# Layer 3's second products of a graph network, from plain fp32 to high and low parts

## What was changed

Layer 3's second products are taken in high and low parts: three float32r products stand for each fp32 one. W23 is split once, ahead of the graphs. Each finished hidden tile is split into hid_hi (four slots, which lie where the aj rows lie) and hid_lo (in place of hid). In half 0 the high copy is GpSimd's (ScalarE's for the first tile) and the low part VectorE's; in half 1 the high copy is ScalarE's and the low part GpSimd's. Some orders change as well: on PE the aj rows, two turns of attention and the rms row; on ScalarE the covered biases, exps and high copies; on VectorE the next graph's statistics, normalization, attention sums, scores and denominators. diag3 moves into hid, and layer 2's hidden tiles swap halves.

```diff
-        W23 = sb("W23", [P, HT3, D])
+        W23_hi = sb("W23_hi", [P, HT3, D], F32R)
+
+        with ExitStack() as place:
+            W23 = sb("W23", [P, HT3, D], F32, place)
+        W23_lo = sb("W23_lo", [P, HT3, D], F32R)
...
-                for f, hi, lo in ((W12_f, W12_hi, W12_lo), (W13_f, W13_hi, W13_lo)):
+                for f, hi, lo in ((W12_f, W12_hi, W12_lo), (W13_f, W13_hi, W13_lo), (W23, W23_hi, W23_lo)):
...
-    hid = sb("hid", [P, HT3, HALF])
+
+    with ExitStack() as place:
+        hid = sb("hid", [P, HT3, HALF], F32, place)
+    hid_lo = sb("hid_lo", [P, HT3, HALF], F32R)
+
+
+    diag3 = hid[:, 0:2, :].rearrange("p a (k n) -> p (a k) n", n=P)
...
+        hid_hi = sb("hid_hi", [P, 4, HALF], F32R, place)
...
+    def tile_used(eng, b, h, m):
+
+        if m < HT3 - 1:
+            eng.wait_ge(s_hid_used, b * 2 * (HT3 - 1) + h * (HT3 - 1) + m + 1)
+        else:
+            eng.wait_ge(s_out, out_count(b, 3, h, 1))
+
+    def slot_free(eng, b, h, m):
+
+        if h == 1 or m >= 4:
+            tile_used(eng, b, h if m >= 4 else 0, (m + 4) % HT3)
+        elif b < GRAPHS - 1:
+            eng.wait_ge(s_masked, (b + 2) * NT)
...
-            def second_step(b, layer, h, m):
-                W2, count = (W22, HT2) if layer == 2 else (W23, HT3)
+            def second_step2(b, h, m):
                 if m == 0:
                     for j in range(2):
-                        out_free(b, layer, h, j)
-                if layer == 2:
-                    pe.wait_ge(s_relu, b * 2 * HT2 + h * HT2 + m + 1)
-                    src = hid[:, h * HT2 + m, :]
-                else:
-                    pe.wait_ge(s_silu, hid3_count(b, h, m))
-                    src = hid[:, m, :]
+                        out_free(b, 2, h, j)
+                pe.wait_ge(s_relu, b * 2 * HT2 + h * HT2 + m + 1)
+                src = hid[:, relu_slot(h, m), :]
                 for t in HALF_TILES:
                     mm = nc.tensor.matmul(out_bank[t // 2][:, t % 2 * D:(t % 2 + 1) * D], src[:, t * P:(t + 1) * P],
-                                          W2[:, m, :], start=(m == 0 and t % 2 == 0), stop=(m == count - 1 and t % 2 == 1))
-                    if m == count - 1 and t % 2 == 1:
+                                          W22[:, m, :], start=(m == 0 and t % 2 == 0), stop=(m == HT2 - 1 and t % 2 == 1))
+                    if m == HT2 - 1 and t % 2 == 1:
                         mm.then_inc(s_out, 1)
-                if layer == 3 and h == 0 and m < HT3 - 1:
+
+            def second_step3(b, h, m):
+                if m == 0:
+                    for j in range(2):
+                        out_free(b, 3, h, j)
+                pe.wait_ge(s_hid_lo[h], b * HT3 + m + 1)
+                hi, lo = hid_hi[:, m % 4, :], hid_lo[:, m, :]
+                for t in HALF_TILES:
+                    cols = slice(t * P, (t + 1) * P)
+                    for n, (l, r) in enumerate(((hi, W23_hi), (hi, W23_lo), (lo, W23_hi))):
+                        mm = nc.tensor.matmul(out_bank[t // 2][:, t % 2 * D:(t % 2 + 1) * D], l[:, cols], r[:, m, :],
+                                              start=(m == 0 and t % 2 == 0 and n == 0),
+                                              stop=(m == HT3 - 1 and t % 2 == 1 and n == 2))
+                    if m == HT3 - 1 and t % 2 == 1:
+                        mm.then_inc(s_out, 1)
+                if m < HT3 - 1:
...
-                        second_step(b - 1, 3, 1, m)
+                        second_step3(b - 1, 1, m)
...
-                    if k == 4 and not last:
+                    if k == 6 and not last:
...
-                if not last:
-                    turn_att(b + 1, 0)
                 a_ready(b, 3, 0)
                 for m in range(HT3):
                     hidden_tile(b, 3, 0, m)
-                    if not last and m == 4:
-                        turn_att(b + 1, 1)
+                    if not last and m in (0, 4):
+                        turn_att(b + 1, m // 4)
...
+                rms_row(b, 0)
                 if not last:
                     turn_att(b + 1, 3)
-                rms_row(b, 0)
                 a_ready(b, 3, 1)
                 for m in range(HT3):
                     hidden_tile(b, 3, 1, m)
-                    second_step(b, 3, 0, m)
+                    second_step3(b, 0, m)
...
+            def tile_hi(b, h, m):
+                slot_free(act, b, h, m)
+                act.wait_ge(s_silu, hid3_count(b, h, m))
+                nc.scalar.activation(hid_hi[:, m % 4, :], hid[:, m, :], ACT.Copy).then_inc(s_hid_hi[h], 1)
+
             def graph(b, buf, first, last):
                 if not first:
-                    for m in range(HT3):
+                    for m in range(6):
                         silu(b - 1, 1, m)
-                for t in tiles(0):
-                    cover_bias(b, t)
+                        tile_hi(b - 1, 1, m)
                 agg_hi(b, 1, 0)
-                for k in range(4):
+                turn_col_hi(b, 0, 0)
+                if not first:
+                    silu(b - 1, 1, 6)
+                    tile_hi(b - 1, 1, 6)
+                turn_col_hi(b, 1, 0)
+                if not first:
+                    silu(b - 1, 1, 7)
+                    tile_hi(b - 1, 1, 7)
+                for k in range(2, NT):
                     turn_col_hi(b, k, 0)
-                    cover_bias(b, 4 + k)
-                for k in range(4, NT):
-                    turn_col_hi(b, k, 0)
+                    for t in (2 * k - 4, 2 * k - 3):
+                        if t < NT:
+                            cover_bias(b, t)
...
+                silu(b, 0, 0)
+                tile_hi(b, 0, 0)
+                silu(b, 0, 1)
...
+            def tile_hi(b, m):
+                slot_free(pool, b, 0, m)
+                pool.wait_ge(s_silu, hid3_count(b, 0, m))
+                nc.gpsimd.tensor_copy(hid_hi[:, m % 4, :], hid[:, m, :]).then_inc(s_hid_hi[0], 1)
+
+            def tile_lo(b, m):
+                pool.wait_ge(s_hid_hi[1], b * HT3 + m + 1)
+                nc.gpsimd.tensor_tensor(hid_lo[:, m, :], hid[:, m, :], hid_hi[:, m % 4, :].bitcast(F32),
+                                        ALU.subtract).then_inc(s_hid_lo[1], 1)
...
+                for k in range(2):
                     diagonal(b, k)
+                if not first:
+                    for m in range(4):
+                        tile_lo(b - 1, m)
+                for k in range(2, 4):
+                    diagonal(b, k)
+                if not first:
+                    for m in range(4, HT3):
+                        tile_lo(b - 1, m)
                 for t in range(NT):
...
+                tile_hi(b, 1)
+                for t in range(NT):
+                    if t + 2 < HT3:
+                        tile_hi(b, t + 2)
+                    if not last:
                         x_low(b + 1, 0, t, 1 - buf)
...
+            def tile_lo(b, m):
+                dve.wait_ge(s_hid_hi[0], b * HT3 + m + 1)
+                nc.vector.tensor_tensor(hid_lo[:, m, :], hid[:, m, :], hid_hi[:, m % 4, :].bitcast(F32),
+                                        ALU.subtract).then_inc(s_hid_lo[0], 1)
...
-                if not last:
-                    statistics(b + 1, 0, 0, 1 - buf)
                 turn_col_lo(b, 2, 0)
                 turn_col_lo(b, 3, 0)
                 if not last:
-                    normalize(b + 1, 0, 0, 1 - buf)
+                    statistics(b + 1, 0, 0, 1 - buf)
                 turn_col_lo(b, 4, 0)
                 turn_col_lo(b, 5, 0)
                 if not last:
-                    attention_sums(b + 1, range(2), 1 - buf)
+                    normalize(b + 1, 0, 0, 1 - buf)
                 if not first:
...
-                    attention_sums(b + 1, range(2, 4), 1 - buf)
-                    statistics(b + 1, 0, 1, 1 - buf)
+                    attention_sums(b + 1, range(4), 1 - buf)
                 residual(b, 1, 1, buf)
                 turn_col_lo(b, 3, 1)
+                turn_col_lo(b, 4, 1)
                 statistics(b, 1, 1, buf)
-                turn_col_lo(b, 4, 1)
                 turn_col_lo(b, 5, 1)
+                if not last:
...
+                    sink_arguments(b + 1)
+                agg_lo(b, 3, 0)
+                if not last:
                     denominators(b + 1)
-                agg_lo(b, 3, 0)
-                if not last:
-                    turn_lo(b + 1, 0)
...
+                scale_hidden(b, 0, 1)
+                tile_lo(b, 0)
+                scale_hidden(b, 0, 2)
                 if not last:
                     turn_lo(b + 1, 3)
-                for m in range(1, 3):
-                    scale_hidden(b, 0, m)
                 for m in range(HT3):
+                    if m + 1 < HT3:
+                        tile_lo(b, m + 1)
```

(86 more changed lines are left out.)

## The computation

```python
def _L3_gnn_ref(x, adjacency, epsilon, W1, b1, rms_weight, W2, b2):
    neighbor_sum = jnp.einsum('bnm,bmd->bnd', adjacency, x)
    agg = epsilon * x + neighbor_sum
    h = jnp.einsum('bnd,dh->bnh', agg, W1) + b1        # 256 -> 1024
    h = jax.nn.silu(_rmsnorm(h, rms_weight))
    out = jnp.einsum('bnh,hd->bnd', h, W2) + b2        # 1024 -> 256: the second products
    return out
...
    x = _layernorm(x + _L0_gnn_ref(x, adj, ...), axis=-1)
    x = _layernorm(x + _L1_gnn_ref(x, adj, ...), axis=-1)
    x = _layernorm(x + _L2_gnn_ref(x, adj, ...), axis=-1)
    x = _layernorm(x + _L3_gnn_ref(x, adj, ...), axis=-1)
```

## Baseline

| | before |
|---|---|
| time, median of 3 runs | 3025.85 us (3023.73 to 3031.58) |
| the profiled execution's own time | 3028.88 us |
| span in its profile | 3027.1 us |
| granted TensorE clock, mean | 0.977 |
| busy: PE / PEld / DVE / ACT / POOL | 93% / 78% / 70% / 45% / 31% |
| chain that ended last, by engine | PE 46%, DVE 34%, issue 5%, DMA 4%, ACT 3%, POOL 2% |

### Profiler output for the unedited kernel

One profiled execution on the slowest core, in us unless ns is written; L12 is line 12 of the kernel. 1 busy time (PEld: TensorE's weight loads), 2 busy tenths in 40 slices (PEclk: granted clock), 3 DMA queues, 4 the chain that ended last, 5 costly groups with the idle time before them and its releaser, 6 DMA issues.

```text
span 3027.1 us, 39239 instructions
## 1 busy us (share of the span) xinstructions
PE 2807.9 (93%) x14026; PEld 2347.0 (78%) x14026; DVE 2104.3 (70%) x4707; ACT 1349.4 (45%) x2500; POOL 940.7 (31%) x1120
## 2 busy tenths in 40 slices
PE   4728999999999999999999999999999999999997
PEld 4627787888888787878878787877878788787886
DVE  3276678686867768586876859587786868677534
ACT  0232544536363453636354363535446363544524
POOL 1113234232333324233423423332342323333230
PEclk8959999999999999999999999999999999999998
DMA  4013040210304021120403022040402203040100
GB/s 135 6 69 126 1 140 1 78 62 24 117 1 139 1 85 55 42 98 1 139 1 114 27 69 71 5 136 1 140 1 74 67 20 120 1 139 1 55 15 15
DMA packets 205490, 180.92 MB, mean 60 GB/s; under 512 B 17616, under 2 KB 186992, under 8 KB 205296
## 3 DMA queue, kind: packets, MB, share of 16 engines
q1 hardware_dynamic: 197728, 177.06, 18.2%
q10 hardware_dynamic: 7568, 1.34, 0.3%
HBM read 161.17 MB, written 17.19 MB: 59 GB/s over the span
## 4 chain that ended last, share of the span: by engine, by line
PE 46%; DVE 34%; issue 5%; DMA 4%; ACT 3%; POOL 2%; SPq 1%; DVEq 0%; POOLq 0%; ACTq 0%
PE bank L764 15%; PE bank L780 14%; DVE att L1269 5%; DVE att L1274 4%; DVE stat L1218 4%; DVE sq_sum L1241 4%; PE bank L724 3%; PE bank L726 3%; PE bank L725 3%; PE bank L675 3%; DVE mt_lo L1176 2%; DVE scratch L1257 2%; DVE x_even L1233 2%; DVE x_odd L1233 2%; DVE a_lo L1190 2%
## 5 line engine op out<-in xcount | busy, mean ns | idle before, releaser
L780 PE MATMUL bank<-W,hid 128*128 128x256 f32 x3072 | 707.9, 381 | 10.7 <-ACT hid L987 10.7
L780 PEld LDWEIGHTS bank<-W,hid 128*128 128x128 f32 x3072 | 578.7, 191 | 97.1 <-issue 17.0
L724 PE MATMUL bank<-mt_hi,x_hi 128*128 128x512 f32 x1536 | 632.5, 412 | 0.0
L726 PE MATMUL bank<-mt_hi,x_lo 128*128 128x512 f32 x1536 | 603.5, 393 | 0.0
L725 PE MATMUL bank<-mt_lo,x_hi 128*128 128x512 f32 x1536 | 601.5, 392 | 0.0
L1300 DVE TENSOR_TENSOR sq_sum<-sq_sum,scratch 128x512 f32<-128x512 f32 x224 | 155.1, 692 | 376.1 <-ACT scratch L982 376.1
L764 PE MATMUL bank<-a_hi,W_hi 128*128 128x512 f32 x768 | 331.1, 431 | 24.6 <-DVE a_lo L1190 24.6
L726 PEld LDWEIGHTS bank<-mt_hi,x_lo 128*128 128x128 f32 x1536 | 289.6, 189 | 63.9
L919 ACT ACTIVATE mt_hi<-bank 128x512 fp32r<-128x512 f32 x256 | 152.5, 596 | 416.7 <-PE bank L689 416.7
L724 PEld LDWEIGHTS bank<-mt_hi,x_hi 128*128 128x128 f32 x1536 | 290.9, 189 | 58.3 <-issue 4.9
L725 PEld LDWEIGHTS bank<-mt_lo,x_hi 128*128 128x128 f32 x1536 | 291.4, 190 | 50.2
(11 more groups left out here) (137 smaller groups left out, 4718.4 us busy)
## 6 DMA issues: line engine op xcount, KB each, us to landing
att<-in_adj SPq DMA_DIRECT2D x128, 512.0 KB, 8.1
adj_col<-in_adj SPq DMA_DIRECT2D x256, 256.0 KB, 3.0
out<-x_even SPq DMA_DIRECT2D x64, 128.0 KB, 2.7
out<-x_odd SPq DMA_DIRECT2D x64, 128.0 KB, 2.8
x_even<-in_x SPq DMA_DIRECT2D x56, 128.0 KB, 4.6
x_odd<-in_x SPq DMA_DIRECT2D x56, 128.0 KB, 3.7
G<-in_L_gnn_W SPq DMA_DIRECT2D x2, 2560.0 KB, 13.8
W_f<-in_L_gnn_W SPq DMA_DIRECT2D x1, 1024.0 KB, 9.1
```

The lines of the kernel that those rows point to most:

```text
L724: nc.tensor.matmul(dst[:], hi, mt_hi[:, k, cols], start=k == 0, stop=False)
L726: mm = nc.tensor.matmul(dst[:], lo, mt_hi[:, k, cols], start=False, stop=done)
L780: mm = nc.tensor.matmul(out_bank[t // 2][:, t % 2 * D:(t % 2 + 1) * D], src[:, t * P:(t + 1) * P], W2[:, m, :], start=(m == 0 and t % 2 == ...
```

## Expected

TensorE was taken to set the pace where the change acts, with VectorE, ScalarE and GpSimd following. From 3026 us, minus 84 for products, plus 30 for start-up waits, minus 25 for reorders gave 2947 us, range 2918 to 2987.

## Timing with the edit

Run time went down by 2.2%.

| | before | changed kernel |
|---|---|---|
| time, median | 3026.69 us (4 runs, 3023.73 to 3031.58) | 2959.39 us (4 runs, 2958.11 to 2959.64) |
| ratio, 95% interval | | 0.9775 [0.9758, 0.9792] |
| span of the profiled execution | 3027.1 us | 2957.8 us |
| granted TensorE clock, mean | 0.977 | 0.979 |
| busy us: PE / DVE / ACT / POOL | 2807.9 / 2104.3 / 1349.4 / 940.7 | 2744.2 / 2281.0 / 1416.0 / 1270.1 |

The timeline of PE in the changed kernel, against the earlier trace rows: the first and last product of one tile of half 0, the first of the next tile, and a tile of half 1 between two turns.

What follows compares the result with a forecast made beforehand.

Steps and rivals of the forecast that it cites:

- The price of the products: Layer 3's second products on TensorE: twelve high/low products starting every 0.117 us take 1.40 us a tile, against 1.73 us for four fp32.
- The predicted gain of 84 us: Layer 3's second products on TensorE: 0.33 us less a tile, 16 tiles a graph, 16 graphs.
- The added work: Eight high copies and eight low differences in each half, on other engines: start-up wait about 1 us a half, 30 us in all.
- the 1.42 us that was assumed: GpSimd's time for one 128x512 low difference, taken from the nearest profile row.
- the slow outcome that the prediction named: GpSimd's differences at 2.1 us each, late biases and longer VectorE order: PE loses 6 us a graph, about 3040 us; slower 0.06.
- The orders: Reorders take back about 25 us of PE's waits for aj columns and a_lo, 52 us of them outside the first, longest.
- should keep up: GpSimd's low differences at 1.42 us stay below PE's 1.40 + 0.44 us for a tile and a turn.

## Review

### Why the prediction was right, and which of its steps did not hold

**The cause.** The kernel fell from 3026.69 to 2959.39 us because the second products of a layer 3 tile take 1.40 us as twelve high/low products and took 1.73 us as four plain fp32 ones, and because the new orders keep PE supplied meanwhile. Neither gives this alone:

| | old orders | new orders |
|---|---|---|
| plain fp32 products | 3023.85 us | 3003.95 us |
| products in high and low parts | 3083.46 us | 2959.39 us |

The split costs 60 us in the old orders and saves 45 in the new ones; the orders are worth 20 us without the split and 124 with it.

**The price of the products: right.** The prediction took 0.117 us for a high/low product of 256 columns from layer 1's output products, and the new ones start every 0.117 us; a turn and a tile repeat every 1.85 us in place of 2.17. The Trainium skill, FP8 and Floating Point Precision, section TensorE Precision Notes, counts four passes for true fp32. If a float32r product is taken as one pass, an estimate by that count is three passes against four, a ratio of 0.75; the traces give 1.40 / 1.73 = 0.81. The predicted gain of 84 us, 0.33 us for each of 256 tiles, came nearly in full in PE's work: between the kernels of equal orders, without and with the split, PE's busy time fell by 76 us (2820.1 to 2744.2).

**The added work: near in total, wrong in place.** The prediction gave 30 us for about 1 us of start-up wait in each half. Between the kernels of equal orders PE's idle time rose by 27 us (186.8 to 213.6). The start-up wait is there in half 0 alone, 0.98 us in most graphs and 15.9 in all; half 1 has none but 4.7 us in the last graph. Further parts are 4.7 us more at the turns and 3.4 us ahead of the graphs, where PE waits behind the one split of W23, a cost that the prediction left out. With all low differences left out and PE's work unchanged the kernel took 2939.09 us, so they cost 20 us. GpSimd's low parts took 1.30 us, near the 1.42 us that was assumed and far from the 2.1 us of the slow outcome that the prediction named.

**The orders: right in size, wrong in kind.** The prediction booked them as a term of their own, minus 25 us of PE's waits for aj (VectorE's attention rows) and a_lo (the low part of the neighbour sums). Alone they measured minus 20, and those waits fell by 23 us. But the step that GpSimd "should keep up" compared that engine's pace with PE's and did not ask what stands behind the added instructions on ScalarE. With the split put into the old orders, ScalarE's first copy of a turned adjacency column came after eight silus, eight high copies and four biases, PE waited 4.36 us at the third turn of a graph, and the granted clock fell from 1.00 to a mean of 0.66 behind that wait. Putting back this one order of ScalarE in the changed kernel gave 3023.8 us, ratio 0.9998 [0.9989, 1.0008] to the kernel before: without it the whole gain is gone. It does not suffice: put alone into the old orders with the split it gave 3105.39 us. There the biases that it delays hold GpSimd's rstd (the factor of the next graph's normalization), and VectorE, still in its old order, waits 6.36 us for that rstd ahead of the parts that PE needs. That VectorE's order is its partner follows from that trace and was not tested by a run.

So a sum of separate terms came out because the change holds both halves. For the split by itself the same terms would say 54 us faster (84 less 30), and it measured 60 us slower. The prediction did not see that its terms depend on each other; that the new orders included the ones that the split needs was, for the forecast, luck. The slow outcome that the prediction named, 3040 us by a slow GpSimd with late biases and VectorE's longer order, was the right kind of danger, but it came by ScalarE's order and with GpSimd at 1.30 us a tile; the late biases did hold VectorE in the run just told.

**The 12 us between 2947 and 2959.** With the new orders the split gave 45 us where the terms said 54, and the orders alone 20 where they said 25; that is 14 us, and the kernel before itself measured 3026.69 beside the one and 3023.85 beside the other. What remains after the change is little slack: with four of a tile's twelve products left out, 120 us by their spacing, the kernel took 2899.02 us, 60 us less, and PE's waits at the turns rose from 14.6 to 42.8 us.

### What to carry to other kernels

When cheaper products on the bound engine are paid for with small copies on its followers, look at what stands behind those copies in each follower's order: here one order of ScalarE, with silus, copies and biases ahead of a bank's release, cost 64 us (2959.39 against 3023.8) on an engine that is busy 48% of the span. Reorder the followers together, since the release moved forward on one engine can push something back that another waits for, as the late biases did here. And measure the split and the orders apart, because their effects did not add.

### What the runs showed of the hardware that was not expected

Beside GpSimd's back-to-back 128x512 subtractions VectorE's 128x256 tensor_scalar instructions take over three times as long. In the changed kernel, first with GpSimd's low parts beside them, then without:

```profile
1590.96 5.19 POOL L1161 TENSOR_TENSOR hid_lo<-hid,hid_hi 128x512 fp32r<-128x512 f32 x4 [0.64 <-ACT hid_hi L1030]
1591.38 4.92 DVE L1309 TENSOR_SCALAR x_odd<-x_odd,mv,rstd 128x256 f32<-128x256 f32 x4
...
1612.07 1.38 DVE L1309 TENSOR_SCALAR x_odd<-x_odd,mv,rstd 128x256 f32<-128x256 f32 x4 [1.97 <-POOL rstd L1131]
```

Four normalizations took 4.92 us in place of 1.38, about one for each subtraction of 1.30 us; without the low parts the mean of all normalizations fell from 567 and 560 ns to 454 and 462. The Trainium skill, SBUF — State Buffer, section Who interferes with whom, says that VectorE in a 2-port mode, which tensor_scalar can enter, and GpSimd share one port pair, and that whichever issues first holds it for a whole instruction while the other blocks. The trace agrees in that about one normalization ends for each subtraction; in which mode VectorE ran no run here shows.

The first high/low product behind a group of turns or behind a wait costs more: 0.20 us to the next start, where the following ones take 0.12 (in the changed kernel, starts at 1089.78, 1089.98 and 1090.10 behind a turn; at 1047.66, 1047.86 and 1047.97 behind a wait).
